# Moving the low-part subtraction of expert weights from VectorE to GpSimd in two mixture-of-experts layers

### What does this kernel compute?

```python
E, K, F = 8, 2, 256
probs = softmax(x @ Wr)                      # x is the layer-normed activation
topk_w, topk_idx = top_k(probs, K)
topk_w = topk_w / sum(topk_w)
for i in range(E):
    w_i = sum(topk_w * (topk_idx == i))
    h = silu(x @ Wg[i]) * (x @ Wu[i])
    output += w_i * (h @ Wd[i])
```

### What was edited?

The subtraction that makes a low part is issued on GpSimd. GpSimd makes the low part of expert 0 before the scatters of batch 0, those of experts 2b+1 and 2b+2 after the scatters of batch b, and that of expert 7 after those of batch 3. VectorE's two passes for each batch and its two after the tile table are gone. Waits, buffers and operands are the same.

```diff
             @block.gpsimd
             def _(pool):
+                def split_lo(e):
+                    pool.wait_ge(c.up_hi.s, c.up_hi.at(0, e + 1))
+                    hi = split[:, e * 2 * UNIT:e * 2 * UNIT + UNIT]
+                    nc.gpsimd.tensor_tensor(split[:, e * 2 * UNIT + UNIT:(e + 1) * 2 * UNIT], raw[:, e % 2],
+                                            hi.bitcast(F32), ALU.subtract).then_inc(c.up_lo.s, 1)
+
                 pool.wait_ge(c.s_fill[layer].s, 16 * (E2 + 1))
+                split_lo(0)
                 for b in range(B):
                     pool.wait_ge(c.slot_ready.s, c.slot_ready.at(0, b + 1))
                     pool.wait_ge(c.rows_copied.s, c.rows_copied.at(0, b + 1))
...
                                 in_=rows_[:, b % 2, k, i, :], in_offset=None).then_inc(c.rows_landed[b % 2].s, 16)
+                    split_lo(2 * b + 1)
+                    if b + 1 < B:
+                        split_lo(2 * b + 2)
...
             def _(dve):
...
-                def split_lo(e):
-                    dve.wait_ge(c.up_hi.s, c.up_hi.at(0, e + 1))
-                    hi = split[:, e * 2 * UNIT:e * 2 * UNIT + UNIT]
-                    nc.vector.tensor_tensor(split[:, e * 2 * UNIT + UNIT:(e + 1) * 2 * UNIT], raw[:, e % 2],
-                                            hi.bitcast(F32), ALU.subtract).then_inc(c.up_lo.s, 1)
...
                 for b in range(1, B):
                     normalise(b)
-                    split_lo(2 * b - 2)
-                    split_lo(2 * b - 1)
                     choose(b)
                     assign(b)
                 order()
-                split_lo(E2 - 2)
-                split_lo(E2 - 1)
```

### Where does the old version spend its time?

One profiled execution on the slowest core, in us unless ns is written; L12 is line 12 of the kernel. 1 busy time (PEld: TensorE's weight loads), 2 busy tenths in 40 slices (PEclk: granted clock), 3 DMA queues, 4 the chain that ended last, 5 costly groups with the idle time before them and its releaser, 6 DMA issues. The chain is left out here.

```text
span 2965.7 us, 41908 instructions
## 1 busy us (share of the span) xinstructions
PE 2466.0 (83%) x13880; PEld 1662.7 (56%) x13880; DVE 1450.5 (49%) x4299; ACT 752.4 (25%) x1295; POOL 695.3 (23%) x891
## 2 busy tenths in 40 slices
PE   0399999669599999966958999999999848888885
PEld 0144444457365655655747888888888634434444
DVE  0155556533656465653354333343334665555456
ACT  0044344334010110123412222222222102232321
POOL 0000000333354354533321122222222001122210
PEclk9999999679799999977979999999999768889887
DMA  9800000342300000024230000000000000000000
GB/s 328 244 1 0 0 0 0 101 150 78 117 1 0 0 0 0 0 94 147 81 117 5 10 15 15 15 1 15 15 1 1 26 0 1 1 0 1 1 0 29
DMA packets 70437, 119.71 MB, mean 40 GB/s; under 512 B 4688, under 2 KB 61520, under 8 KB 68240
## 3 DMA queue, kind: packets, MB, share of 16 engines
q1 hardware_dynamic: 63472, 99.15, 10.4%
q0 software_dynamic: 6816, 18.69, 1.7%
HBM read 61.37 MB, written 56.44 MB: 40 GB/s over the span
## 5 line engine op out<-in xcount | busy, mean ns | idle before, releaser
L855 PE MATMUL banks<-back 32*128 32x512 f32 (+3 forms) x1088 | 358.0, 588 | 38.2 <-DVE back L865 29.1
L1715 PE MATMUL banks<-lin_parts 128*128 128x512 f32 x1152 | 307.9, 413 | 19.0 <-DVE lin_parts L1971 15.6
L1092 ACT ACTIVATE back<-banks 128x1024 f32<-128x1024 f32 (+3 forms) x256 | 216.5, 863 | 301.7 <-PE banks L976 301.6
L869 DVE TENSOR_REDUCE back<-banks 128x1 f32<-128x512 f32 x272 | 176.2, 687 | 212.4 <-PE banks L855 207.4
L1906 DVE TENSOR_TENSOR lin_rows<-banks,back 128x512 f32<-128x512 f32 x128 | 88.6, 692 | 390.4 <-PE banks L1728 390.3
L1715 PEld LDWEIGHTS banks<-lin_parts 128*128 128x128 f32 x1152 | 213.3, 194 | 75.9 <-issue 31.6
L976 PE MATMUL banks<-back 32*128 32x512 f32 (+3 forms) x1024 | 236.8, 573 | 7.5 <-ACT back L848 4.0
L855 PEld LDWEIGHTS banks<-back 32*128 32x128 f32 x1088 | 132.8, 195 | 193.2 <-DVE back L869 77.8
L2036 POOL TENSOR_TENSOR lin_rows<-lin_rows,back 128x256 f32<-128x256 f32 x112 | 82.7, 739 | 453.2 <-ACT back L1869 451.7
L1322 PE MATMUL banks<-xt,back 128*128 128x512 f32 x320 | 151.2, 617 | 10.4 <-PEq L407 10.4
L1509 POOL TENSOR_TENSOR lin<-lin 128x512 f32<-128x512 f32 x80 | 101.5, 1269 | 244.8 <-DVE lin L1446 244.8
(11 more groups left out here) (274 smaller groups left out, 4706.6 us busy)
## 6 DMA issues: line engine op xcount, KB each, us to landing
sorted_rows<-empty_tile SPq DMA_DIRECT2D x16, 2064.0 KB, 18.9
moe<-ffn SPq DMA_DIRECT2D x16, 768.0 KB, 5.2
moe<-sorted_rows SPq DMA_DIRECT2D x78, 129.0 KB, 2.2
moe<-results SPq DMA_DIRECT2D x16, 512.0 KB, 4.9
back<-p_raw SPq DMA_DIRECT2D x8, 1024.0 KB, 5.0
lin_late<-p_late SPq DMA_DIRECT2D x2, 2048.0 KB, 11.0
back<-p SPq DMA_DIRECT2D x1, 3600.0 KB, 17.1
back<-p SPq DMA_DIRECT2D x2, 1792.0 KB, 8.2
```

What stands on the lines that cost most here:

```text
L855: nc.tensor.matmul(bank[:, 0:n], qs[head_rows[j], hg, qi * P:(qi + 1) * P], ks[head_rows[j], hg, 0:n], start=True, stop=True).then_inc(D.f ...
L869: ins = nc.vector.tensor_reduce(mx[:, qi, j:j + 1], bank[:], AX, ALU.max)
L1092: nc.scalar.activation(pt[:, (kt % 2) * 2 + pair, :, q0:T], two[:, :, q0:T], ACT.Exp, scale=0.25).then_inc(A.free.s, 2)
L1715: mm = nc.tensor.matmul(bank[:], wp[:, a, m, kd, r * P:(r + 1) * P], xp[:, b, x, kd, :], start=((a, x, kd) == (0, 0, 0)), stop=((a, x, kd) ...
```

### What were the times without the change?

| what | before |
|---|---|
| time, median of 3 runs (lowest to highest) | 2965.14 us (2962.76 to 2969.18) |
| profiled execution: its own time / its span | 2967.61 us / 2965.7 us |
| TensorE busy | 2466.0 us (83%) |
| VectorE busy | 1450.5 us (49%) |
| ScalarE busy | 752.4 us (25%) |
| GpSimd busy | 695.3 us (23%) |
| GpSimd token-row scatters (L603), both layers | 64, 74.6 us busy, 83.0 us idle before them |
| ScalarE high parts (L524) | 16, median 1483 ns |
| VectorE low parts (L621) | 16, median 1746 ns |
| raw expert weights from DRAM | 16 loads of 768 KB, 5.2 us from issue to landing |
| sorted tiles from DRAM | 78 loads of 129 KB, 2.2 us from issue to landing |

### What was expected?

The landing of GpSimd's scatters bounds the stage before the tiles; GpSimd's 67.7 us of gapless work ends 8.5 us later per layer, 17 us for both, taken as 16: 2981 us, range 2970 to 2993.

### Faster or slower?

Slower: a run takes 1.4% more time than it did.

| | before | after |
|---|---|---|
| time, median (lowest to highest) | 2963.95 us (2958.51 to 2969.18), 4 runs | 3005.81 us (3002.08 to 3009.48), 4 runs |
| after / before | | 1.0141, 95% interval 1.0118 to 1.0164 |
| span of the profiled execution | 2965.7 us | 3007.6 us |
| GpSimd busy | 695.3 us | 738.9 us |
| VectorE busy | 1450.5 us | 1463.3 us |

The change makes the kernel 42 us slower. VectorE is a surprise already in this table: 16 passes of 1.75 us have left it, 28 us in all, and yet it is busy for 13 us more.

A forecast was written before the change was run, and what follows sets the result against it.

The forecast's parts named there:

- 17 by the sum: Both expert layers together: 8.5 us later for each layer, 17 us in all, of which the prediction took 16.
- VectorE's own pair was hidden in its wait: Choosing chain: after its 3.41 us pair VectorE idles another 3.43 us until TensorE's router products, so removal buys nothing directly.
- A scatter issued while VectorE's pair runs is slow: GpSimd's scatters: one took 2.28 us instead of 0.96; without the pair a batch's eight should take 10.1 us.
- A pass takes 3.9 us on GpSimd: GpSimd's added low-part pass: 1.30 us for 512 columns in a pass of the same kind, so 3.9 us for 1536.
- the 1.72 ns per column named as the way to no loss: Strongest way to end not slower: at GpSimd's longest pass's rate one takes 2.6 us, GpSimd ends at 614.6, time 2965 us.
- From the first scatter on GpSimd works without a gap, 67.7 us: GpSimd from 555.85: 4 x 10.1 + 7 x 3.9 us of work, to 623.6, against a release at 615 before.
- the slots of batch 3 would come at 607: Later low parts delay raw loads and ScalarE's high parts; slots come about 607, still before GpSimd is ready at 609.6.
- forecast 8.5: Stage before the tiles: GpSimd's work ends at 623.6 against a release at 615 before, 8.5 us later for each layer.
- The later raw loads: Later low parts hold back the raw loads and so ScalarE's high parts; batch 3's slots move to about 607.

### Why was the prediction wrong?

The direction was right, the size was not: 16 us forecast (17 by the sum), 42 measured.

**The main cause.** The passes on GpSimd do not only take GpSimd's time, they stop VectorE's small operations, and the slots of the next batch, for which GpSimd itself waits, hang on those. A cast of 32 columns took 7.38 us instead of 0.20, beside a pair of passes of 6.80 us, and GpSimd then stood idle for 4.7 us. A kernel that kept GpSimd occupied just as long (3.5 us in place of each 3.43 us pass) with steps of one column, leaving out the rest of the low parts, had casts of 0.53 us at most, and its stage before the tiles (from the first raw load to the first expert product) took 83.0 and 81.3 us, against 93.1 and 92.3 with the whole passes and 74.8 and 74.6 before. So of the 18 us for each layer some 7.5 are GpSimd's occupied time and 10.5 are the stops. Twice 18 is 36 of the 42 us; the last 6 lie in stretches of unchanged code, whose length varied by as much among all the profiles taken, and their cause is not shown.

**VectorE's own pair was hidden in its wait, so removing it buys nothing: right.** With the passes gone from both engines (one column of them left, TensorE reading the high part for the low one) the stage took 76.9 and 75.1 us, no less than before.

**A scatter issued while VectorE's pair runs is slow, and becomes shorter without it: right.** A batch's eight scatters took 11.5 us before the change and 9.9 us after, predicted 10.1.

**A pass takes 3.9 us on GpSimd: too long.** It took 3.43. The row that it came from, 1.30 us for 512 columns, was scaled by three along with its fixed cost. With each pass cut into three pieces of 512 columns, the three took 3.70 us (about 1.23 each) and the whole pass 3.43, so the fixed cost explains 0.27 of the 0.47 us, and the other row's longer time the rest. Nor did the pass run at the 1.72 ns per column named as the way to no loss: it took 2.23. From a figure of the Trainium skill (GPSIMD Engine Reference, section 3.1 Elementwise, 4497 ns for 2048 columns with two inputs) an estimate by proportion is 3.37 us; the trace agrees within 2%.

**From the first scatter on GpSimd works without a gap, 67.7 us: the step that failed.** The work was 63.5 us (39.6 of scatters, 23.9 of passes), less than forecast, but it took 76.4, since GpSimd stood idle 12.9 us: 1.72 for a late high part, and 1.68, 4.74 and 4.73 for slots. The prediction checked that the slots of batch 3 would come at 607, ahead of GpSimd at 609.6, with VectorE's operations at their old durations. They came at 619.9, and GpSimd had been ready since 615.5. It counted that VectorE's passes slow a scatter of GpSimd, and did not ask what GpSimd's passes do to VectorE. With 24 one-column steps in place of each pass, where the stops are all but gone, GpSimd stood idle 1.2 us and took 65.9 us from the first scatter to the last step. Its stages before the tiles were 8.2 and 6.7 us longer than before, forecast 8.5. So the sum of the work was sound, and what it lacked was the stops.

The Trainium skill (SBUF — State Buffer, section Who interferes with whom) states that VectorE and GpSimd share one pair of ports to on-chip memory as an exclusive lock, and that the one that comes second is blocked for the whole instruction of the first; it names casts, copies and operations with a scalar, where their operands meet its conditions, and two-input operations against a GpSimd instruction that reads. The trace agrees with the kinds (a cast of 7.38 us, a scalar operation of 3.41, a two-input one of 1.30). On the length it goes further: a cast was held by two passes in a row, and with each pass cut in three, six pieces of about 1.23 us still held it for 7.91 us.

**The later raw loads** make high parts late, as predicted, but behind the stops: in batch 1, GpSimd's wait of 1.72 us for a high part comes from two stops on VectorE, of 0.92 and 1.30 us in place of 0.17, which held ScalarE's exponential and the high part behind it back by 1.9 us. In batch 2, ScalarE waits 7.16 us for raw weights, and is ready at 596.3, before VectorE gives it the next rows at 599.9.

**The order of the passes counts too.** Moved between the second and third scatter of each batch, into VectorE's 6.75 us wait for TensorE, one pass of two left the cast at 0.18 us, and the stage before the tiles took 88.9 and 89.1 us instead of 93.1 and 92.3 (ratio to the kernel before 1.0099, with the change 1.0141, intervals that overlap). The moved pass met a step of the reciprocal root in batch 0 instead (4.12 us against 0.17), and the other one two small two-input operations (3.54 us together against 0.29), so the gain in the two stages was 7 us, a third of the 21 expected.

### What carries over to other kernels?

Before a piece of work goes from VectorE to GpSimd, look at what VectorE runs while GpSimd would: if GpSimd's next work waits for a chain of small VectorE operations, each long GpSimd instruction can be paid for twice, once in its own time and once in the chain that it stops. A window in which VectorE waits for another engine is the place for such an instruction, and whether it stays there in every batch has to be checked. And work hidden in an engine's wait gives nothing back when it leaves.

### What did the runs show of the hardware that was not expected?

- A VectorE cast of 32 columns (0.2 us alone) that is shown to start 0.5 us before a GpSimd pass lasted until the passes had ended: 7.38 us with two of 3.4 us, 7.91 us with six of about 1.23 us. With one pass of each batch moved, a step of the reciprocal root (0.17 us alone) started 0.65 us before a pass and lasted until its end too, 4.12 us. A start ahead of the pass did not help, and the gap between GpSimd instructions did not let the cast in; in another batch of the kernel with the six pieces a scalar operation got in after one (1.25 us).
- The busy time of an engine can hide a stop: VectorE's rose by 13 us as 28 us of passes left it, since a stopped instruction is shown as busy.
- GpSimd steps of one column follow each other every 0.145 to 0.155 us, and beside them VectorE's operations on 4 to 32 columns kept 0.16 to 0.37 us, but for one cast of 0.53 us in each layer.
